# Softmax reciprocals on 8 sums per query, spread over channels by GpSimd, with the weighting ahead of the transposes

### What is the reference?

```python
Q = (x @ W_Q.T).reshape(b, s, H, HD).transpose(0, 2, 1, 3)   # K and V alike; H = 16, HD = 16
attn = jnp.einsum('bhqd,bhkd->bhqk', Q, K) / jnp.sqrt(jnp.float32(HD))
attn = jnp.where(causal[None, None], attn + bias[None], -jnp.inf)
attn = jax.nn.softmax(attn, axis=-1)
out = jnp.einsum('bhqk,bhkd->bhqd', attn, V)
out = out.transpose(0, 2, 1, 3).reshape(b, s, d)
return out @ W_O.T
```

### Which lines change?

The reciprocal is taken on 69x8 sums instead of on 69x128 copies of them, and a GpSimd product with ones spreads it to 69x128; that product stands in GpSimd's order behind the spreading of the keys of step s+2. ScalarE no longer sums the last four heads: VectorE sums all eight. ScalarE's exponentials of step s+1 are divided into two functions, with the copy of step s between them; in step 0 of a group that copy comes after the expert's. VectorE normalises step s-1 ahead of the sums of step s. TensorE does the weighting (and the expert) ahead of the transposes of the exponentials, and transposes the reciprocals behind them.

```diff
--- before.py
+++ after.py
@@ -115,7 +115,7 @@
         kbd_ready = sem("kbd_ready")
         s_ready, max_done, shifted_ready = sem("s_ready"), sem("max_done"), sem("shifted_ready")
         probs_ready, pt_ready, pt_done = sem("probs_ready"), sem("pt_ready"), sem("pt_done")
-        den_ready, rden_ready = sem("den_ready"), sem("rden_ready")
+        den_ready, recip_ready, rden_ready = sem("den_ready"), sem("recip_ready"), sem("rden_ready")
         pv_ready, dt_done, on_ready = sem("pv_ready"), sem("dt_done"), sem("on_ready")
 
         of_hi, of_lo = sem("of_hi"), sem("of_lo")
@@ -171,6 +171,8 @@
         probs = msb("probs", [S, 2, HC * SP1])
         pt = msb("pt", [S, 2, HC, SP1])
         den = msb("den", [S, 2, HC])
+        recip = msb("recip", [S, 2, HC])
+        unit = msb("unit", [S, P])
         rden = msb("rden", [S, 2, P])
         oden = msb("oden", [P, 2, S])
         mid.close()
@@ -467,17 +469,20 @@
             def weigh(par, step, s):
 
                 c, sample = step % DC, step // DC
-                pe.wait_ge(rden_ready, s + 1)
                 after(pe, on_ready, s)
-                nc.tensor.transpose(psum[:, O_BANK, P:P + S], rden[:, c, :], ident[0:S, 0:S])
                 pe.wait_ge(pt_done, s + 1)
                 for odd in range(2):
                     for j in range(HC // 2):
                         pair = sample * (H // 2) + c * (HC // 2) + j
-                        last = mm(psum[2 * HD * j:2 * HD * (j + 1), O_BANK, 0:S],
-                                  v2[:, par, pair, odd * HD:odd * HD + 2 * HD], pt[:, c, 2 * j + odd, 0:S],
-                                  start=odd == 0, stop=odd == 1)
-                last.then_inc(pv_ready, 1)
+                        mm(psum[2 * HD * j:2 * HD * (j + 1), O_BANK, 0:S],
+                           v2[:, par, pair, odd * HD:odd * HD + 2 * HD], pt[:, c, 2 * j + odd, 0:S],
+                           start=odd == 0, stop=odd == 1)
+
+            def turn_denominators(step, s):
+
+                c = step % DC
+                pe.wait_ge(rden_ready, s + 1)
+                nc.tensor.transpose(psum[:, O_BANK, P:P + S], rden[:, c, :], ident[0:S, 0:S]).then_inc(pv_ready, 1)
 
             def expert(e, mc):
 
@@ -496,12 +501,15 @@
                         if nxt == 0:
                             pe.wait_ge(q_ready, g * DC + 2 * DC)
                         scores(par if nxt else 1 - par, nxt, s + 1)
-                    turn_probs(step, s)
                     if step == EXPERT_STEP:
                         last_bank_free(pe, g, "expert", step, last_group)
                         expert(e, par)
-                    if not (isinstance(g, int) and g == 0 and step == 0):
+                    begun = not (isinstance(g, int) and g == 0 and step == 0)
+                    if begun:
                         weigh(par if step else 1 - par, (step - 1) % STEPS, s - 1)
+                    turn_probs(step, s)
+                    if begun:
+                        turn_denominators((step - 1) % STEPS, s - 1)
                     if not last_group:
                         last_bank_free(pe, g, "proj", step)
                         misc(g + 1, step)
@@ -519,6 +527,7 @@
             group_pairs(pe, group)
             group(GROUPS - 1, 1, E - 1, last_group=True)
             weigh(1, STEPS - 1, GROUPS * STEPS - 1)
+            turn_denominators(STEPS - 1, GROUPS * STEPS - 1)
 
 
 
@@ -696,12 +705,14 @@
                 act.wait_ge(max_done, s + 1)
 
                 after(act, pt_ready, s - 1)
-                after(act, rden_ready, s - 1)
                 for h in range(QUAD):
                     nc.scalar.activation(probs[:, c, (QUAD + h) * SP1:(QUAD + h) * SP1 + S],
                                          psum[0:S, 2 * c + 1, h * SP1:h * SP1 + S], ACT.Exp,
-                                         bias=rowmax[:, c, QUAD + h:QUAD + h + 1],
-                                         accum_out=den[:, c, QUAD + h:QUAD + h + 1])
+                                         bias=rowmax[:, c, QUAD + h:QUAD + h + 1])
+
+            def shifted_exponentials(step, s):
+
+                c = step % DC
                 act.wait_ge(shifted_ready, s + 1)
                 quad = probs[:, c, 0:QUAD * SP1]
                 nc.scalar.activation(quad, quad, ACT.Exp).then_inc(probs_ready, 1)
@@ -719,15 +730,22 @@
             def group(g, par, e, last_group=False):
                 for step in range(STEPS):
                     s = g * STEPS + step
-                    turned_probs(step, s)
-                    if not (last_group and step == STEPS - 1):
+                    ahead = not (last_group and step == STEPS - 1)
+                    if ahead:
                         exponentials((step + 1) % STEPS, s + 1)
-                    if step == 0 and not (last_group or isinstance(g, int) and g == 0):
-
-                        after(act, proj_ready, g * STEPS + (3 * DC))
-                        copy(xg_hi[:], group_columns(g + 1)).then_inc(xs_hi, 1)
                     if step == EXPERT_STEP:
+                        if ahead:
+                            shifted_exponentials((step + 1) % STEPS, s + 1)
+                        if not (last_group or isinstance(g, int) and g == 0):
+
+                            after(act, proj_ready, g * STEPS + (3 * DC))
+                            copy(xg_hi[:], group_columns(g + 1)).then_inc(xs_hi, 1)
                         expert(g, e, par)
+                        turned_probs(step, s)
+                    else:
+                        turned_probs(step, s)
+                        if ahead:
+                            shifted_exponentials((step + 1) % STEPS, s + 1)
                     if not last_group:
                         misc(g + 1, 1 - par, step)
 
@@ -742,6 +760,7 @@
                     copy(xg_hi[:], group_columns(1)).then_inc(xs_hi, 1)
                 misc(0, 0, step)
             exponentials(0, 0)
+            shifted_exponentials(0, 0)
             group(0, 0, 0)
             group_pairs(act, group)
             group(GROUPS - 1, 1, E - 1, last_group=True)
@@ -843,7 +862,8 @@
             nc.gpsimd.memset(kt_hi[:, :, :, :, S:SP1].bitcast(F32), 0.0).then_inc(pads_ready, 1)
             nc.gpsimd.memset(kt_lo[:, :, :, :, S:SP1].bitcast(F32), 0.0).then_inc(pads_ready, 1)
             nc.gpsimd.memset(v2[:, :, :, HD:2 * HD], 0.0).then_inc(pads_ready, 1)
-            pool.wait_ge(pads_ready, 3)
+            nc.gpsimd.memset(unit[:], 1.0).then_inc(pads_ready, 1)
+            pool.wait_ge(pads_ready, 4)
             pool.wait_ge(c_in, 80)
 
             def spread_keys(g, par, step, s):
@@ -867,6 +887,18 @@
                         spread_keys(g, par, later, s)
                     elif not last_group:
                         spread_keys(g + 1, 1 - par, later, s)
+                    spread_reciprocals(step, s - 2)
+
+            def spread_reciprocals(step, s):
+
+                c = step % DC
+                pool.wait_ge(recip_ready, s + 1)
+
+                after(pool, pv_ready, s - 1)
+                nc.gpsimd.tensor_tensor(out=rden[:, c, :].rearrange("p (h d) -> p h d", d=HD),
+                                        in0=recip[:, c, :].rearrange("p (h o) -> p h o", o=1).to_broadcast([S, HC, HD]),
+                                        in1=unit[:].rearrange("p (h d) -> p h d", d=HD), op=ALU.mult
+                                        ).then_inc(rden_ready, 1)
 
             spread_keys(0, 0, 0, 0)
             spread_keys(0, 0, 1, 1)
@@ -1032,14 +1064,12 @@
 
                 c = step % DC
                 dve.wait_ge(probs_ready, s + 1)
-                nc.vector.tensor_reduce(out=den[:, c, 0:QUAD], in_=probs[:, c, 0:QUAD * SP1].rearrange(
+                nc.vector.tensor_reduce(out=den[:, c, :], in_=probs[:, c, :].rearrange(
                     "p (h k) -> p h k", k=SP1)[:, :, 0:S], op=ALU.add, axis=AX_X).then_inc(den_ready, 1)
                 dve.wait_ge(den_ready, s + 1)
 
-                after(dve, pv_ready, s - 1)
-                nc.vector.reciprocal(rden[:, c, :].rearrange("p (h d) -> p h d", d=HD),
-                                     den[:, c, :].rearrange("p (h o) -> p h o", o=1).to_broadcast([S, HC, HD])
-                                     ).then_inc(rden_ready, 1)
+                after(dve, rden_ready, s - 1)
+                nc.vector.reciprocal(recip[:, c, :], den[:, c, :]).then_inc(recip_ready, 1)
 
             def normalise(step, s, sample):
 
@@ -1065,10 +1095,10 @@
                         tt(out=xg_lo[:], in0=group_columns(g + 1), in1=xg_hi[:], op=ALU.subtract).then_inc(xs_lo, 1)
                     if step == EXPERT_STEP:
                         expert(g, e, par)
+                    if not (isinstance(g, int) and g == 0 and step == 0):
+
+                        normalise((step - 1) % STEPS, s - 1, g * GS + (step - 1) // 2)
                     denominators(step, s)
-                    if not (isinstance(g, int) and g == 0 and step == 0):
-
```

(3 more changed lines are left out.)

### What did one profiled run look like?

How to read it: one execution, slowest core, us unless ns; L and a number is a source line. 1 busy time by engine, 2 the same in 40 slices (tenths; PEclk the granted TensorE clock), 3 DMA queues, 4 the chain that set the end, 5 groups by cost and what they waited for, 6 DMA issues and landing times.

```text
span 855.3 us, 22493 instructions
## 1 busy us (share of the span) xinstructions
PE 789.7 (92%) x6911; PEld 653.8 (76%) x6911; DVE 675.8 (79%) x1814; ACT 528.9 (62%) x1929; POOL 501.8 (59%) x527
## 2 busy tenths in 40 slices
PE   5899589999999999999999999987999999999997
PEld 4777578888888888888888888775777777777774
DVE  2678378888898889888988898875889888888894
ACT  3653367867687777677777877652555555555553
POOL 1535165756575557556655665621777676777776
PEclk9997699999999999999999999956999999999999
DMA  9620002002002001020020020000000000000000
GB/s 303 256 74 0 0 2 89 14 2 98 0 0 98 0 19 79 0 98 0 0 98 0 0 98 0 1 1 1 14 18 18 18 18 17 16 19 18 18 18 22
DMA packets 13663, 33.09 MB, mean 39 GB/s; under 512 B 2159, under 2 KB 8818, under 8 KB 11581
## 3 DMA queue, kind: packets, MB, share of 16 engines
q1 hardware_dynamic: 13632, 32.70, 11.3%
HBM read 28.17 MB, written 4.52 MB: 38 GB/s over the span
## 4 chain that ended last, share of the span: by engine, by line
PE 52%; DVE 20%; issue 13%; ACT 9%; SPq 2%; DVEq 1%; POOL 1%; DMA 1%; ACTq 0%; POOLq 0%
PE psum L360 11%; PE psum L463 9%; PE psum L361 8%; PE psum L362 8%; PE psum L486 7%; ACT probs L701 4%; PE psum L477 4%; PE psum L450 3%; DVE normed L967 2%; DVE gtmp L1142 2%; PE psum L472 1%; DVE stats L938 1%; ACT probs L707 1%; DVE hid L1155 1%; DVE gtmp L1140 1%
## 5 line engine op out<-in xcount | busy, mean ns | idle before, releaser
L859 POOL TENSOR_TENSOR kbd_hi<-kt_hi,head_mask 128x560 fp32r<-128x560 f32 x128 | 144.1, 1126 | 185.2 <-PE psum L362 176.5
L701 ACT ACTIVATE probs<-psum,rowmax 69x69 f32<-69x69 f32 x512 | 153.4, 309 | 9.9 <-DVE rowmax L1022 9.2
L859 POOL TENSOR_TENSOR kbd_lo<-kt_lo,head_mask 128x560 fp32r<-128x560 f32 x128 | 143.8, 1123 | 0.0
L613 ACT ACTIVATE pt<-psum 69x552 f32<-69x552 f32 x128 | 80.2, 627 | 79.7 <-PE psum L463 79.7
L1040 DVE RECIPROCAL rden<-den 69x128 f32<-69x128 f32 x128 | 121.5, 949 | 5.6
L782 ACT ACTIVATE scaled<-psum,gtmp 128x256 f32<-128x256 f32 (+1 forms) x210 | 88.0, 471 | 58.6 <-DVE gtmp L1146 39.1
L360 PE MATMUL psum<-me_hi,x_h 128*128 128x512 f32 (+1 forms) x280 | 119.4, 427 | 0.1
L362 PE MATMUL psum<-me_lo,x_h 128*128 128x512 f32 (+1 forms) x280 | 110.7, 395 | 0.0
L361 PE MATMUL psum<-me_hi,x_l 128*128 128x512 f32 (+1 forms) x280 | 110.6, 395 | 0.0
L701 ACT ACTIVATION_READ_ACCUMULATOR probs<-psum,rowmax 69x1 f32 x512 | 101.1, 197 | 0.0
L360 PE MATMUL psum<-kbd_hi,qt_hi 128*69 128x280 f32 x256 | 100.0, 390 | 0.0
(11 more groups left out here) (114 smaller groups left out, 1981.5 us busy)
## 6 DMA issues: line engine op xcount, KB each, us to landing
win_s<-in_w_in SPq DMA_DIRECT2D x8, 1024.0 KB, 4.9
wout_s<-in_w_out SPq DMA_DIRECT2D x8, 1024.0 KB, 6.9
xs<-in_x_t SPq DMA_DIRECT2D x9, 768.0 KB, 7.7
out<-hid SPq DMA_DIRECT2D x69, 64.0 KB, 1.9
hid<-in_base SPq DMA_DIRECT2D x1, 1792.0 KB, 12.5
win_s<-in_w_patch SPq DMA_DIRECT2D x1, 768.0 KB
raw_qkv<-in_w_qkv SPq DMA_DIRECT2D x1, 768.0 KB, 8.3
hid<-in_base SPq DMA_DIRECT2D x1, 256.0 KB, 8.2
```

What stands on the lines that cost most here:

```text
L613: return nc.scalar.activation(dst, src, ACT.Copy, scale=scale)
L701: nc.scalar.activation(probs[:, c, (QUAD + h) * SP1:(QUAD + h) * SP1 + S], psum[0:S, 2 * c + 1, h * SP1:h * SP1 + S], ACT.Exp, bias=rowmax ...
L859: last = nc.gpsimd.tensor_tensor(out=dst[:, c], in0=k, in1=mask, op=ALU.mult)
```

### What were the times without the change?

| | |
|---|---|
| median of 3 runs | 855.9 us (855.55 to 878.55) |
| the profiled execution | 857.1 us, span 855.3 us |
| mean granted TensorE clock | 0.958 |
| busy share of the span | PE 92%, DVE 79%, ACT 62%, POOL 59% |
| scores of one step on TensorE, first start to last end | 412.82 to 413.99 us |
| `normalise` of one step on VectorE, start of the copy to end of the product | 413.91 to 414.45 us |
| copy of transposed exponentials (`pt`, L613) | 0.63 us |
| exponentials of one of the last four heads (L701), then its sum's read-out | 0.31 us, 0.20 us |
| expert product in step 0 of a group, from first weight load to the end of the last one | 401.10 to 404.42 us |

### What did the forecast say?

No single engine sets the attention's pace; the change closes a two-step loop through GpSimd, 3.3 us a step against 3.03. Six or seven steps at +0.3 less 0.6 us give +1.3 per group, 16 groups about +20: 875 us, range 850 to 892.

### Did it help?

The edit cost 2.3% of the run time.

The changed kernel took 878.96 us in the median of 4 runs (873.67 to 883.38). Against runs of the kernel before on the same chip the ratio is 1.023, with a 95% interval of 1.0145 to 1.0315: slower, by about 20 us. Some executions, of the kernel before above all, took over 1.5% longer than the fastest of the same kernel; the ratios, and from here on the medians, are those of the others. The profiled execution took 873.67 us, the fastest of the four, span 871.9 us, at a mean granted clock of 0.957 (0.958 before), so the clock does not explain the difference.

What follows compares the result with a forecast made beforehand.

Steps and rivals of the forecast that it cites:

- slower by over 2%: Whole kernel: the likeliest of three cases, chance 0.54, against 0.34 for within 2% and 0.12 for faster by over 2%.
- The loop's length: Attention, scores of step s to those of s+2 through VectorE and GpSimd: 6.65 us for two steps, 3.3 against 3.03 each.
- The expert's step: Attention, 7.7 us once per group: moved weighting and transposes fill TensorE's wait for the expert's copies, giving back 0.6 us.
- The sum over a group: Attention, group of 28.9 us: six or seven steps at +0.3 us less 0.6 us, about +1.3 us per group.
- The delay behind ScalarE's `pt` copy: ScalarE: the copy of transposed exponentials, now behind the exponentials, delays projection copies on which VectorE waits; no size given.
- "VectorE is full where a projection has to be split": Plain attention steps of 3.03 us: VectorE full at split projections; the change relieves it of about 0.5 us per step.
- The way to the other side: Loop hides behind overestimated handovers, plain steps go at TensorE's about 2.9 us, expert's step keeps its gain: 830 us.

### Why the prediction came true, and which sizes were off

The prediction was 875 us, with a range of 850 to 892 us and slower by over 2% as the likeliest case. Measured were 878.96 us, 1.023 times the kernel before (1.0145 to 1.0315). The mechanism was the forecast one; that the time came out so near is in part luck, since the sum per group was put too high and the last groups, told below, grew by more than that sum.

**The main cause is GpSimd's order.** The change put the spreading of step s-1's reciprocals ahead of the keys of step s+2. Those reciprocals come only after VectorE's maxima of step s, so the scores of s+2 hang on the scores of s through eight links on three engines, 6.51 us for two steps in the trace. The plain steps of the attention went from 3.03 to 3.27 us. With nothing but GpSimd's two jobs put in the other order the kernel took 842.04 us, 0.979 of the kernel before: the loop costs more than the whole loss. With the spreading done twice, one of the two into a tile that nobody reads, it took 898.96 us, and each plain step grew by 0.18 us, half of the 0.36 us added; GpSimd's idle time did not help, since it was idle waiting for a link of the loop.

**The loop's length** had been put at 6.65 us from rows of the kernel before and measured 6.51. Normalise (0.5 us) and the 8-head sums (0.73, measured 0.75 with the handover) held, and the spreading was 0.36 us from its start to the next, near the estimate of 0.35, which the elements alone do not give (128 of 560 at 1.12 us are 0.26); its recorded 0.40 us overlaps the next product. The small reciprocal took 0.20 us instead of 0.15; the shift was passed 0.08 us early, because the copy of normalise starts before it ends; and the handovers between engines came to about 0.2 us instead of 0.35.

**The expert's step** had been credited with 0.6 us a group for moving the weighting and the transposes into TensorE's wait. By the starts of GpSimd's work it went from 7.71 to 7.09 us: 0.62 us. How the change of a group divides into this step and the plain ones hangs on the start that is taken. From one step's first score on TensorE to the next, the expert's step went from 7.73 to 6.90 us and plain steps from 3.03 to 3.28; from VectorE's maxima it is 6.84 to 6.87 and 3.16 to 3.28. On TensorE the trace bears the idea out: the expert's product starts about 1.1 us behind the step's first score instead of 1.9, and the next scores follow 5.83 us behind the product's start, as before, though the transposes of the exponentials now stand in between. The weighting had already stood there in the kernel before.

**The sum over a group was put too high**: +1.3 us a group was forecast, and +0.91 measured (28.94 to 29.85 us). The forecast took +0.3 us for six or seven plain steps; measured is +0.22 in the mean of seven. The total came out near the forecast although this term was smaller. From the first key product to the first step of the output projection the profiled attention is 16.2 us longer (472.4 to 488.6): the first group and its lead-in take the same (41.8 and 41.6 us), the next thirteen groups 11.4 us more (377.2 to 388.6, 0.87 each in the mean), and the last two together 5.0 us more (53.4 to 58.4), where the forecast had 2.6; the cause of that excess is open. The rest of the 20 us lies between the runs: the profiled one is the fastest of the changed kernel's four (873.67 us, against a median of 878.96).

**The delay behind ScalarE's `pt` copy** had been named as a second loss. In the changed kernel the trace shows next to nothing of it: two plain steps take 6.52 us with a projection to split (417.57 to 424.09) and 6.51 us without (433.82 to 440.33). It is a second loop, over one step, read from the trace as 3.21 us, just under the 3.27 us of the first; no run moved the copy back. It showed when the first loop was shortened: with normalise put back behind the sums the kernel took 865.09 us, where 845 to 858 had been expected, because the steps with a projection to split stopped at 3.2 us.

**"VectorE is full where a projection has to be split"** fits the kernel before, where VectorE's maxima waited only 7.6 us in the whole run. But it says nothing of what relief is worth. With the reciprocals alone moved to GpSimd, and all other orders as before, VectorE lost 0.75 us of each step, yet plain steps went from 3.03 to 3.01 us and the kernel to 855.64 us (0.991 of the kernel before, 0.984 to 0.998). VectorE's maxima then waited 47.3 us: the loop through GpSimd, there 5.72 us for two steps, and a loop of about 3.06 us a step through ScalarE stood just behind VectorE's load.

**The way to the other side**, 830 us with plain steps at about 2.9 us, is what the kernel comes near to once the loop is open: with the keys ahead of the reciprocals on GpSimd, plain steps take 2.97 us and the kernel 842.04 us.

### What carries over to other kernels?

Before work is moved to an engine with idle time, write down what that engine does next and who waits for it: on an engine that works in order, as GpSimd did here, everything behind the moved work waits for that work's inputs, and here that joined two jobs that had been independent. Then add up the links until the chain comes back to its start, divide by the number of steps that it spans, and compare that with the present step; of several such loops the longest sets the step, and the next one is what remains when it is opened. An engine's busy share shows neither: GpSimd was 63% busy, VectorE 73%.

### What did the runs show of the hardware beyond the forecast?

A reciprocal on VectorE is dear by the element: 949 ns for 128 elements per partition and 199 ns for 8 make 6.25 ns each, against 1.04 ns for a summed element (426 ns for 276, 713 ns for 552). The Trainium skill, page "VectorE: DVE Perf Modes", section "First, the fixed hardware budget", says that the reciprocal is an iterative divide with a repeat count of 8; the trace agrees in kind, with 6 times the cost of a summed element, and does not show the count.

A product with broadcast operands on GpSimd took 1124 ns for 560 elements per partition and 400 ns for 128: by an estimate from these two, 1.68 ns an element and some 0.19 us fixed. The Trainium skill, page "GPSIMD Engine Reference", section "3.1 Elementwise — side-by-side cycle accounting", gives 4497 ns for a sum of two inputs of 2048 elements. An estimate from that figure is 2.2 ns an element. The sums and differences without broadcast in the same trace agree with it: 735 ns for 256 elements and 1872 ns for 768 make 2.22 ns each. The products with broadcast operands are cheaper, and for them the measurement decides.
